# First half of the last output projection moved inside the last attention pair, and an earlier first staging

**Trace summary.** The page is one execution under the profiler, slowest core; times in us unless marked ns, Lnnn a source line. Parts: engine busy times, 40 slices in busy tenths (PEclk is TensorE's granted clock), DMA queues, the critical chain, the costliest instruction groups (busy, mean ns, idle before and its releaser), DMA issues.

```text
span 582.9 us, 11053 instructions
## 1 busy us (share of the span) xinstructions
PE 530.4 (91%) x3538; PEld 330.8 (57%) x3538; DVE 423.5 (73%) x1423; ACT 259.2 (44%) x430; POOL 98.8 (17%) x215
## 2 busy tenths in 40 slices
PE   6989999878886999999999999999998886999995
PEld 2856777743563545555555555545543563577774
DVE  5886888784892777767678676776730499788874
ACT  2843222235423555465645546555477352122222
POOL 2200000012951121121211212121122111000000
PEclk7989999989996999999999999999999998899999
DMA  9994000000251000000000000000000160000002
GB/s 182 179 277 137 24 2 2 1 5 0 87 206 53 2 28 30 28 26 8 24 28 28 29 21 21 18 27 30 1 3 0 59 187 1 1 2 2 2 3 72
DMA packets 25095, 26.70 MB, mean 46 GB/s; under 512 B 6705, under 2 KB 18577, under 8 KB 25041
## 3 DMA queue, kind: packets, MB, share of 16 engines
q1 hardware_dynamic: 24176, 25.63, 16.4%
q10 hardware_dynamic: 864, 0.36, 0.2%
HBM read 17.04 MB, written 8.78 MB: 44 GB/s over the span
## 4 chain that ended last, share of the span: by engine, by line
PE 69%; DVE 15%; POOL 4%; issue 4%; ACT 3%; SPq 2%; DMA 2%; DVEq 0%; POOLq 0%; ACTq 0%
PE ps L1538 12%; PE ps L1602 12%; PE ps L1256 10%; PE ps L1575 9%; PE ps L1342 6%; PE ps L1357 5%; PE ps L1373 3%; DVE summed L1095 2%; PE ps L1534 2%; POOL nl L507 2%; DVE mxh L1098 2%; DVE xn L818 2%; PE ps L1247 2%; ACT probs L729 1%; DVE stats L794 1%
## 5 line engine op out<-in xcount | busy, mean ns | idle before, releaser
L729 ACT ACTIVATE probs<-ps 128x1024 f32<-128x1024 f32 (+2 forms) x192 | 148.2, 809 | 115.6 <-PE ps L1575 115.5
L1098 DVE TENSOR_REDUCE mxh<-ps 128x1 f32<-128x512 f32 (+2 forms) x176 | 117.4, 690 | 49.0 <-PE ps L1538 47.0
L1538 PE MATMUL ps<-Kst,Qst 120*128 120x512 f32 (+3 forms) x384 | 133.0, 412 | 7.1 <-DVE mxh L1098 3.9
L1538 PEld LDWEIGHTS ps<-Kst,Qst 120*128 120x128 f32 x384 | 67.0, 192 | 64.2 <-DVE mxh L1095 23.3
L1575 PE MATMUL ps<-Qst,Kst 121*128 121x512 f32 (+3 forms) x384 | 96.3, 357 | 5.3 <-DMA Qst<-qn_d 3.5
L1095 DVE CUSTOM_DVE_ANT_0 summed<-ps,maskf 128x384 f32<-128x384 f32 (+1 forms) x128 | 76.0, 621 | 20.2 <-PE ps L1538 18.4
L487 POOL TENSOR_SCALAR_AFFINE_SELECT probs<-probs 128x256 f32<-128x256 f32 x128 | 52.3, 409 | 225.6 <-ACT probs L729 225.0
L1602 PE MATMUL ps<-probs,Vst 128*32 128x512 f32 (+3 forms) x768 | 82.2, 500 | 1.2 <-POOL probs L487 1.2
L1575 PEld LDWEIGHTS ps<-Qst,Kst 121*128 121x128 f32 x384 | 67.4, 192 | 26.1 <-issue 10.1
L1256 PE MATMUL ps<-onehot,xp 128*128 128x512 bf16 (+1 forms) x264 | 71.4, 398 | 7.5 <-DVE onehot L894 7.0
L894 DVE TENSOR_SCALAR onehot<-iotab,posm 128x128 bf16<-128x128 bf16 (+1 forms) x352 | 60.4, 250 | 0.2
(11 more groups left out here) (180 smaller groups left out, 608.7 us busy)
## 6 DMA issues: line engine op xcount, KB each, us to landing
wgn<-in_L_ffn_gate_up_proj SPq DMA_DIRECT2D x8, 384.0 KB, 7.5
guT_d<-gus SPq DMA_DIRECT2D x6, 384.0 KB, 2.8
gus<-guT_d SPq DMA_DIRECT2D x6, 384.0 KB, 6.0
Kst<-kn_d SPq DMA_DIRECT2D x28, 64.0 KB
Qst<-qn_d SPq DMA_DIRECT2D x28, 64.0 KB
wdn<-in_L_ffn_down_proj SPq DMA_DIRECT2D x8, 192.0 KB, 8.9
dnT_d<-dns SPq DMA_DIRECT2D x6, 192.0 KB, 3.9
dns<-dnT_d SPq DMA_DIRECT2D x6, 192.0 KB, 6.5
```

The costliest lines, as they stand in the source:

```text
L729: e.activation(probs[n % RING][:, 2 * b:2 * b + 2, lo:BANK], ps[:, 2 * b:2 * b + 2, lo:BANK], ACT.Exp, scale=SCALE).then_inc(probs_ready, 1)
L1098: e.tensor_reduce(to, s.rearrange("p (q k) -> p q k", k=w), AX.X, ALU.max).then_inc(mx_ready, 1)
L1538: ins = e.matmul(ps[:, bank, i * w:(i + 1) * w], Qst[p][h][0:ROWS, column(b, jt * P):column(b, jt * P) + P], Kst[p][h][0:ROWS, column(b, o ...
```

**Starting point.**

| | before |
|---|---|
| time, median of 3 runs | 589.75 us (583.32 to 589.77) |
| the profiled execution's own time | 584.68 us |
| its span | 582.9 us |
| TensorE busy | 530.4 us, 91% of the span |
| VectorE busy | 423.5 us, 73% |
| ScalarE busy | 259.2 us, 44% |
| GpSimd busy | 98.8 us, 17% |
| chain that ended last | TensorE 69%, VectorE 15%, GpSimd 4%, issue 4%, ScalarE 3% |
| granted TensorE clock, mean | 0.973 of full speed |

**Computes.**

```python
x = x + 0.5 * _L0_ffn_ref(_layernorm(x), gate_weight, gate_up_proj, down_proj)
x = x + _L0_attn_ref(_layernorm(x), W_kv_down, W_k_up, W_v_up, W_q, W_q_rope, W_k_rope, W_o)
x = x + 0.5 * _L0_ffn_ref(_layernorm(x), gate_weight, gate_up_proj, down_proj)
...
# attention
scores = einsum('bqhd,bkhd->bhqk', q, k) + einsum('bqr,bkr->bqk', q_rope, k_rope)[:, None]
w = softmax(where(causal, -inf, scores / scale), axis=-1)
attn = einsum('bhqk,bkhd->bqhd', w, v).reshape(Bb, Tt, D_MODEL)
return attn @ W_o
...
# experts
logits = x @ gate_weight.T
topw, topi = lax.top_k(softmax(logits), TOP_K)
topw = topw / topw.sum(-1, keepdims=True)
oh = one_hot(topi.reshape(-1), E)
pos = (cumsum(oh, axis=0) * oh).sum(-1) - 1
buf = zeros((E, CAPACITY, H)).at[flat_e, pos].set(flat_x, mode='drop')
```

**Change tried.** Two places change.

Staging: the first half of pair 1 is read back when the first four of the eight sets of low columns are stored, and the other four sets are stored after it. The DMAs are the same; their order on the queue of SyncE is different.

The end of attention: in the last pair, the two groups of tokens (0 and 2) whose queries are in the first half are transposed after the scores of step 10 (of 0 to 11), and multiplied by W_o after those of step 11. VectorE evacuates the transposes, adds the two groups to x and computes their statistics before it normalises the second half of the last pair. The groups 1 and 3 follow after the pair. The group order of the last layer is therefore (0, 2, 1, 3), the banks of the projection are 6, 7, 2, 3, and the order of the work on VectorE and ScalarE in the choice of experts is changed. The table load for the square root stands ahead of the last copy of values, eight idle matmuls are put around the last transpose of the attention output, and those ahead of the first turn of the last layer fall from 20 to 2.

Left out of the diff are functions that only take their group from `ORDER[2 * k][i]` in place of the number they were given (`first_part`, `copy_logits`, `second_part`, `rest_of`, `best`, `choice`, `logits`, `positions`, and the split on GpSimd), and a condition in `masked_positions` on how many groups must be chosen.

```diff
     return (t // BANK * B + b) * BANK + t % BANK
 
 
+def turn_bank(n, i):
+    return WBANK[i] if n == 2 and i < RING else i % RING
+
+
 def piece(c):
     return slice(column(c // HALFQ, c % HALFQ * BANK), column(c // HALFQ, c % HALFQ * BANK) + BANK)
 
...
 BEFORE = [sum(SHARE[:n]) for n in range(NS + 1)]
 NC = N // BANK
 YORDER = (2, 3, 1, 0)
-ORDER = ((0, 1, 2, 3), YORDER, (0, 1, 2, 3))
+HORDER = (0, 2, 1, 3)
+ORDER = ((0, 1, 2, 3), YORDER, HORDER)
+TORDER = ((0, 1, 2, 3), YORDER, HORDER, HORDER)
+WBANK = (6, 7, 2, 3)
 LBANK = ((2, 7), (6, 7))
 PBANK = ((2, 3), (6, 5))
 VALUES = [4 * NC + 2 + 4 * g for g in range(NG)]
...
                 e.wait_ge(scores_done, (pair + 1) * 2 * NS)
                 stage_pair(pair + RING, p, 1)
 
-            for u in range(2 * NC):
-                store_nope(u)
-            stage_shift(0, 0, 0)
             for part in range(2):
+                for u in range(part * NC, (part + 1) * NC):
+                    store_nope(u)
+                if part == 0:
+                    stage_shift(0, 0, 0)
                 for u in range(part * NC, (part + 1) * NC):
                     e.wait_ge(nope_stored[u], 32)
                 stage_pair(1, 1, part)
...
 
             def turned_out(n, i):
 
-                g = YORDER[i] if n == 1 else i
+                g = TORDER[n][i]
                 e.wait_ge(turned, n * NG + i + 1)
-                e.activation(xnT[:, g * BANK:(g + 1) * BANK], ps[:, i % RING, :], ACT.Copy).then_inc(xnT_ready, 1)
+                e.activation(xnT[:, g * BANK:(g + 1) * BANK], ps[:, turn_bank(n, i), :], ACT.Copy).then_inc(xnT_ready, 1)
 
             def transposed(n, after=None):
                 for g in range(NG):
...
             pair_step(0, 0, 0, first=True)
             ring_loop(e, pair_step, 1, NPAIR - 2)
             pair_step(NPAIR - 1, 1, 0)
+            table_for(ACT.Sqrt)
             copy_values(NPAIR - 1, 1)
-            table_for(ACT.Sqrt)
-            transposed(2)
             root(2, 0)
             root(2, 1)
+            turned_out(2, 2)
+            turned_out(2, 3)
+            first_part(1, 0)
+            first_part(1, 1)
             turned_out(3, 0)
-            root(2, 2)
-            first_part(1, 0)
-            root(2, 3)
             turned_out(3, 1)
             copy_logits(1, 0)
+            root(2, 2)
+            root(2, 3)
             table_for(ACT.Exp)
-            first_part(1, 1)
-            turned_out(3, 2)
             copy_logits(1, 1)
             second_part(1, 0)
+            second_part(1, 1)
+            turned_out(3, 2)
             first_part(1, 2)
             turned_out(3, 3)
             copy_logits(1, 2)
             first_part(1, 3)
-            second_part(1, 1)
+            second_part(1, 2)
             copy_logits(1, 3)
-            second_part(1, 2)
             second_part(1, 3)
             exps(1)
             experts(1)
...
 
                 if n == 1:
                     e.wait_ge(wo_done, i + 1)
-                    g, bank = i, 2 + i % RING
+                    g, bank = HORDER[i], WBANK[i]
                 else:
                     e.wait_ge(y_turned, (n // 2) * NG + i + 1)
                     g, bank = YORDER[i], i % RING
...
                     hot(c, p, t)
                 hot(c, p, n - 1).then_inc(hot_ready, 1)
 
+            def choose_first():
+
+                rest_of(0, 0)
+                best(0, 0)
+                norm(0, 3)
+                choice(0, 0)
+                best(0, 1)
+                rest_of(0, 1)
+                choice(0, 1)
+                best(0, 2)
+                rest_of(0, 2)
+                choice(0, 2)
+                best(0, 3)
+                choice(0, 3)
+
+            def half_early():
+
+                for i in range(RING):
+                    e.wait_ge(turned, 2 * NG + i + 1)
+                    e.tensor_copy(xnT[:, HORDER[i] * BANK:(HORDER[i] + 1) * BANK], ps[:, turn_bank(2, i), :]).then_inc(xnT_ready, 1)
+                for i in range(RING):
+                    add(1, i)
+                for i in range(RING):
+                    stat(2, i)
+                for i in range(RING):
+                    moment(2, i)
+                    variance(2, i)
+                normalise(NPAIR - 1, 1)
+                norm(2, 0)
+
+            def choose_second():
+
+                norm(2, 1)
+                rest_of(1, 0)
+                add(1, 2)
+                stat(2, 2)
+                add(1, 3)
+                stat(2, 3)
+                moment(2, 2)
+                variance(2, 2)
+                moment(2, 3)
+                variance(2, 3)
+                rest_of(1, 1)
+                norm(2, 2)
+                best(1, 0)
+                norm(2, 3)
+                choice(1, 0)
+                best(1, 1)
+                choice(1, 1)
+                rest_of(1, 2)
+                best(1, 2)
+                choice(1, 2)
+                best(1, 3)
+                choice(1, 3)
+
             def route(k):
 
-                rest_of(k, 0)
-                best(k, 0)
-                norm(2 * k, 3)
-                choice(k, 0)
-                best(k, 1)
-                rest_of(k, 1)
-                choice(k, 1)
-                best(k, 2)
-                rest_of(k, 2)
-                choice(k, 2)
-                best(k, 3)
-                choice(k, 3)
+                if k == 0:
+                    choose_first()
+                else:
+                    choose_second()
                 rest_of(k, 3)
                 masked_positions(k, 0, 1)
                 below_best(k)
...
                     normalise(pair - 1, 1)
                 if last:
                     normalise(pair, 0)
+                    half_early()
                 else:
                     turned_at = BEFORE[CLOSES[0] + 3]
                     maxima(pair + 1, BEFORE[1], turned_at)
...
             shift(0, 1)
             for pair in range(NPAIR):
                 attend(pair, first=pair == 0, last=pair == NPAIR - 1)
-            normalise(NPAIR - 1, 1)
-            for g in range(NG):
-                add(1, g)
-            front(2)
             route(1)
             experts(1)
             for g in range(NG):
...
 
             def turn(n, i, src, idle=0):
 
-                g = YORDER[i] if n == 1 else i
+                g = TORDER[n][i]
                 e.wait_ge(xnT_ready, n * NG + i + 1)
-                idle_work(i % RING, idle)
+                idle_work(turn_bank(n, i), idle)
                 if n != 2:
                     e.wait_ge(xn_ready, (n - n // 3) * NT + (i + 1) * TG)
                 for q in range(TG):
-                    ins = e.transpose(ps[:, i % RING, q * P:(q + 1) * P], src[:, g * TG + q, :], ident)
+                    ins = e.transpose(ps[:, turn_bank(n, i), q * P:(q + 1) * P], src[:, g * TG + q, :], ident)
                 ins.then_inc(turned, 1)
 
             def transposes(n, src, after=None):
...
                     ins = e.transpose(ps[:, 4 + j, q * P:(q + 1) * P], oS[j][:, q * P:(q + 1) * P], ident)
                 ins.then_inc(o_turned, 1)
 
+            def project_out(i):
+
+                g = HORDER[i]
+                e.wait_ge(xnT_ready, 2 * NG + i + 1 + RING)
+                for t in range(g * TG, (g + 1) * TG):
+                    ins = e.matmul(ps[:, WBANK[i], (t - g * TG) * D:(t - g * TG + 1) * D], xnT[:, t * P:(t + 1) * P], wat[:, 4, :], start=True, stop=True)
+                ins.then_inc(wo_done, 1)
+
             def scores(pair, p, n, unit=None):
                 j, kt = STEPS[n]
                 lo = max(0, kt * P - j * BANK)
...
                         scores(pair + 1, 1 - p, 0)
                     if n == LASTU + 1 and not last:
                         turn_maxima(pair + 1, 1)
+                    if last and n == NS - 3:
+                        e.wait_ge(attn_ready, 2 * NPAIR + 1)
+                        for i in range(RING):
+                            turn(2, i, attn)
+                    if last and n == NS - 2:
+                        for i in range(RING):
+                            project_out(i)
                     weighted(n)
 
             e.wait_ge(shift_in[0][0], 32)
             scores(0, 0, 0)
             for pair in range(NPAIR):
                 pair_step(pair, pair % RING, pair // RING, first=pair == 0, last=pair == NPAIR - 1)
+            idle_work(0, 6)
             turn_out(NPAIR - 1, 1)
+            idle_work(1, 2)
 
 
             e.wait_ge(attn_ready, 2 * NPAIR + 2)
-            transposes(2, attn)
-            for g in range(NG):
-                e.wait_ge(xnT_ready, 2 * NG + g + 1 + RING)
-                e.wait_ge(added, NG + g + 1)
-                for q in range(TG):
-                    t = g * TG + q
-                    ins = e.matmul(ps[:, 2 + g % RING, q * D:(q + 1) * D], xnT[:, t * P:(t + 1) * P], wat[:, 4, :], start=True, stop=True)
-                ins.then_inc(wo_done, 1)
-            turn(3, 0, xn, 20)
-            turn(3, 1, xn, 4)
```

(64 more changed lines are left out.)

**Predicted.** It took TensorE's waits for DMA to bound the start of attention and VectorE's work the end; 589.75 - 2.7 - 5.0 = 582.0 us, shaded to 581.0 us, range 575.5 to 587.0 us.

**Effect.** The edit saved 0.63% of the run time.

The changed kernel takes 583.56 us (median of 20 runs, 579.44 to 587.54) against 587.13 us before (median of 20 runs, 583.06 to 590.31). The ratio is 0.9937, 95% interval 0.9912 to 0.9963: 3.6 us faster, and clear of the noise, though within 2%.

A forecast was written before the change was run, and what follows sets the result against it.

The forecast's parts named there:

- a gain of 7.7 us: Whole changed stretch of attention: 2.7 us at the start plus about 5.0 us at the end.
- That work of VectorE leaves the path: End of attention: about 4.2 us of VectorE's work goes earlier and its idle 3.47 us is filled, 7.7 us together.
- That the insertion delays the last pair by 2.0 us: End of attention: inserted transposes and matmuls delay the last scores, ScalarE and the last weighted sum by about 2.0 us.
- That the start brings 2.7 us: Start of attention: earlier staging of the second half brings the shift row 2.7 us sooner.
- the start of the second half's staging: Start of attention, SyncE's DMA queue: staging of the second half starts near 174.2 us in place of 176.91 us.
- this wait stays behind the first half's wait: Start of attention: TensorE's wait for the first half vanishes, but its wait for the shift row stays; no separate size.
- That the clock might fall in the choice of experts: With 20 idle matmuls gone, TensorE's clock falls to 0.50, giving about 593 us; slower by over 2% had chance 0.03.
- That the expert loop behind it is unchanged: Expert loop after the end of attention: claimed unchanged, with no gain or loss counted.
- That the kernel after may share an unexplained 6 us: Whole kernel: earlier runs lay at 583.3 and 589.8 us, so the changed one may lie some 6 us lower.
- the shade of 1.0 us: Whole kernel: forecast lowered from 582.0 to 581.0 us for the unexplained difference between earlier runs.

**Why the forecast held, and where its steps missed.**

The forecast was 581.0 us in a range of 575.5 to 587.0 us, faster but within 2%; the kernel took 583.56 us, 3.6 us less than before. It was put together from a gain of 7.7 us, of which less than half came. That the number came as near as 2.6 us is partly luck: it starts from 589.75 us, the median of three runs, where twenty gave 587.13 us, and this base and the missing gain err in opposite directions. The main cause of the outcome: VectorE's work and wait did leave the path at the end of attention as forecast, but a new pause of TensorE let its clock fall to half speed in the choice of experts (0.50 of full speed from 470 to 476 us), and 2.3 to 3.7 us of the gain went into waits of VectorE for TensorE there. With 14 more idle matmuls in that pause, and nothing else changed, the kernel took 579.18 us, 7.9 us less than before (587.11 us in that chip job, ratio 0.9863, interval 0.9815 to 0.9911).

In the traces the account closes within 0.2 us. From the first store of low columns to the first gather matmul the gain was 3.4 us in place of 7.7. Of the missing 4.3 us the clock took 3.65 and the start, sized too large, some 1.2; the rest of the end was 0.2 us longer than forecast, and the delay of the last pair 0.5 to 0.7 us smaller.

**That work of VectorE leaves the path: right in kind, and its sum within 0.6 us once the clock stays up.** The forecast said that 4.2 us of additions, statistics and moments and a wait of 3.47 us for the projection leave the stretch behind the last pair, less 0.6 us for idle matmuls: 32.37 - 7.7 + 0.6 = 25.3 us from the last copy of attention values to the first gather. With the clock kept up by idle matmuls it was 25.52 us, and with the cause of the pause removed 24.71 us. In the changed kernel as it is, it was 29.17 us. The terms of this sum were not measured one by one.

**That the insertion delays the last pair by 2.0 us: right in kind, too large.** With the end of attention changed alone, the last copy of attention values came 1.5 us later than before, counted from the first store (299.81 against 298.33 us); between the two kernels that both have the new staging the difference is 1.3 us (298.15 against 296.85 us).

**That the start brings 2.7 us: the term was too large.** Alone it brought 1.5 us to the end of the pairs. The step that failed is the start of the second half's staging, reckoned at 174.2 us with the first store at 155.07 us. (The terms that the forecast lists add up to 175.9 us from the 161.6 us it starts at, or to 174.4 us when the 1.5 us for the first shift row run while the stores land; the trace after has them so, with the first half staged 2.4 us after the issue of the last early store.) It came 22.5 us after the first store, which is 177.6 us on that scale, later than before and not 2.7 us sooner. The eight late stores took 5.6 us to issue, where the forecast had 3.5 us, and the last of them was waited for 4.23 us from its issue, where it had 2.4 us: eight stores that GpSimd's work had spread out before now went out together. What brought the gain was what the forecast had taken as fixed, the landing of the shift row (the row maxima that go by DMA into a row of Q): 3.87 us from issue behind eight stagings, against 5.93 us behind sixteen. The reading that this wait stays behind the first half's wait was right. With the row issued ahead of the second staging it was gone, and the scores came another 0.5 to 0.9 us sooner.

**That the clock might fall in the choice of experts: named as the way to the other side, and it happened in part.** The forecast priced it at 593 us, outside its range, and gave it no chance of its own: its 0.03 was for slower by over 2%, which begins at 601.5 us. The 593 us is also less than its own words give, since 13.68 us stretched by as much again, on top of 581.0 us, make 594.7 us. The waits that came of the clock were 2.3 to 3.7 us, as only part of the stretch ran at half clock, and VectorE had work of its own beside it (busy 8.05 of 12.00 us from 470 to 482 us). The forecast put the fall down to the 20 idle matmuls taken from ahead of the first turn. They were not missed: the clock was 1.00 from 454 to 467 us. It fell further on, behind a pause of 2.46 us ahead of the fourth turn (TensorE's transposes of the last group of tiles), and stayed at 0.50 from 470 to 476 us and 0.67 on average from 476 to 482 us. In that stretch the chain of waits runs through TensorE, from 470.18 to 481.93 us. Rows of it show that the idle matmuls (L1232) which were meant to keep the clock up lie on the path at half speed:

```profile
471.30 0.85 PE ps L1232 x2
472.15 1.55 PE ps L1261 x8
473.70 0.85 PE ps L1232 x2
474.55 1.55 PE ps L1261 x8
```

VectorE waited 1.50 us for logits and 2.24 us for positions, together 3.74 us. The forecast said nothing of what made the pause. The reordering put two of ScalarE's second parts (its casts of the remainders, which GpSimd's subtractions wait for) next to each other, so two subtractions of GpSimd (467.26 to 469.53 us) ran beside the fourth norm on VectorE (the normalisation of four tiles), which took 2.28 us in place of 1.12 us. With these two casts issued two instructions later, the norm took 1.11 us, the pause was 1.30 us, the clock stayed up and the kernel took 578.63 us (ratio 0.9822, interval 0.9776 to 0.9868).

The Trainium skill, on its page "SBUF — State Buffer", section "Who interferes with whom", says that VectorE in a 2-port mode and GpSimd use one pair of ports, and that whichever starts second stands still until the other is through. The trace agrees in what it can show: the first two of the norm's four instructions took 0.66 and 1.19 us, and each ended within 0.1 us of the end of a GpSimd subtraction; the last two took 0.33 us each, and with the two engines apart all four took 0.34 us. In which mode the norm ran, no run here shows. The Trainium skill's page "TensorE: Matmul & The Clock Gate", section "What's actually happening", has the gate at 1.2 GHz when idle and 2.4 GHz when busy; the rows of 0.50 and 1.00 are these two.

**That the expert loop behind it is unchanged: right in the program, loose in the trace.** From the first gather to the last addition the same code took 93.34 us before, 94.85 us after, and between 91.94 and 93.54 us in the five other kernels. The clock differs there. In the trace of before it was 0.68 from 495 to 500 us, and in that of the changed kernel 0.71 there and 0.71 again from 570 to 575 us, against 1.00 in both stretches with the staging changed alone. In the two kernels without the pause (idle matmuls in it, or the casts later) the clock fell at the first gather (0.53 and 0.57), where that of the changed kernel was 1.00, and their loops took 92.43 and 91.94 us all the same. Whether the change has a part in that was not tested.

**That the kernel after may share an unexplained 6 us: of no use.** The twenty runs of before lie between 583.06 and 590.31 us, and those after between 579.44 and 587.54 us, both spread without a gap between two levels, so the shade of 1.0 us had no ground. The same code ahead of the first store took 155.07 to 159.56 us in seven traces, so some 4 us of such a spread can arise before the change acts.

**What to carry to other kernels.**

When work is moved off the engine that sets the pace, look at what the engines beside it then do in the new order: here TensorE's clock fell to half behind a new pause of 2.46 us, and the waits that followed took 2.3 to 3.7 us of a 7.7 us gain. Look for the pause in the trace after the change before placing idle matmuls: here it was no longer where they had been. Removing the pause's cause did at least as well, here an overlap of VectorE with GpSimd that two lines moved undo (578.63 us against 579.18 us; the times don't separate the two mends). Where the spans of two single executions differ by chance as much as the change is worth, measure between marks that both traces have.

**What the hardware did that I had not expected.**

- A norm of four tiles on VectorE took 2.28, 2.28 and 2.28 us in the three kernels in which it ran beside two GpSimd subtractions (2.29 us in a fourth, with idle matmuls), and 1.11 us with GpSimd idle.
- A pause does not tell by its length alone whether the clock falls behind it. In the changed kernel it fell to 0.50 behind matmuls idle for 2.46 us (ahead of the fourth turn) and not behind 2.60 us (ahead of the first gather, 1.00 from 482 to 490 us). Before, with 3.77 us idle ahead of the first gather, the clock from 486 to 490 us was 0.58. What TensorE did ahead of the pause differed too; the runs do not separate the two.
- A 4 KB shift row issued behind sixteen stagings (DMAs of 32 and 64 KB on the same queue) landed 5.93 us after its issue; behind eight of them it took 3.87 us, and 3.72 to 3.97 us in three other kernels with the same staging.
